# Conditional fetches, a reordered expert stage and a fold on GpSimd in a two-layer tower kernel on one Trainium2 core

### What does this kernel compute?

```python
scores = einsum('btd,de->bte', x, router_w); probs = softmax(scores)
routing_weights, routing_idx = top_k(probs, 2)          # 256 tokens x 2, over 16 experts
routing_weights = routing_weights / sum(routing_weights)
combine = einsum('btk,btke->bte', routing_weights, one_hot(routing_idx, 16))
g = einsum('btd,edf->ebtf', x, gate_w)                  # d = 512, f = 192
u = einsum('btd,edf->ebtf', x, up_w)
expert_out = einsum('ebtf,efd->ebtd', silu(g) * u, down_w)
out = einsum('ebtd,bte->btd', expert_out, combine)
h = h + out
...
x = silu(x_gate) * x_up                                 # last layer, 2048 hidden units
x = fwht(x * SU_dp) / SCALE                             # Walsh-Hadamard over the 2048
x = x @ W_down.T * (Wscale_dp * SCALE)
```

### Which lines change?

- A late block's weights are fetched only if the block is used (`cond`), with three fetches for gate and up in place of one (256, 64 and 64 columns) and two for down; the down weights' second part is fetched as the 64 rows that the expert has. The fetches of a unit's downs are issued after the gates of the next unit.
- Gate columns and up columns of a unit are laid out side by side in PSUM (two matmuls per block and chunk in place of one), so that one `Silu` and one VectorE operation make the hidden rows in place of three, and what told odd from even experts (`row_kinds`, `evod`) goes.
- The row's share is summed by ScalarE (`accum_out`) and the turned hidden rows are copied by ScalarE, both in place of VectorE. `weighted_later` takes fewer waits.
- The second gather comes ahead of the first unit; VectorE's order is written out.
- The fold runs on GpSimd. The folded chunks 8 to 11 are turned at the end of the expert stage in place of in the second attention.
- h is added into the experts' PSUM sum at the start (`sum_begun`); VectorE takes the moments from PSUM, ScalarE copies the sum to h. The warm-up products go from 18 and 4 in front of the rank sums to 12.

```diff
-            return 16 * sum(len(blocks(n)) for n in range(u % 3, u + 1, 3))
+            return 16 * sum(len(blocks(n)) * (1 if n < STATIC else 3) for n in range(u % 3, u + 1, 3))
...
-            return 16 * sum(len(blocks(n)) * (1 if n < STATIC else 2) for n in range(u % 3, u + 1, 3))
+            return 32 * sum(len(blocks(n)) for n in range(u % 3, u + 1, 3))
...
+        def gather_bank(b, half):
+            return bank[6 + half] if b == 1 else bank[1 + 4 * half]
+
+        def share_bank(u):
+
+            return bank[7][:, 0:TILES * P] if u == 1 else bank[6][:, 2 * P:]
...
-                if e % 2:
-                    sp.dma_start(dn_raw(e)[:, 0, :], moe_dn[e // 2][:, 1, :]).then_inc(ld_dn[e // 4 % 3], 16)
-                else:
-                    sp.dma_start(dn_raw(e), moe_dn[e // 2][:, 0:3:2, :]).then_inc(ld_dn[e // 4 % 3], 16)
+                own = slice(e % 2 * HALF, (e % 2 + 1) * HALF)
+                sp.dma_start(dn_raw(e)[:, 0, :], moe_dn[e // 2][:, e % 2, :]).then_inc(ld_dn[e // 4 % 3], 16)
+                sp.dma_start(dn_raw(e)[HALF:P, 1, :], moe_dn[e // 2][own, 2, :]).then_inc(ld_dn[e // 4 % 3], 16)
...
-            for u in range(3, UNITS):
-                chosen = {}
+            any_gu = moe_gu.rearrange("e p k n -> (e p) k n")
+            any_dn = moe_dn.rearrange("e p a n -> (e p) a n")
+            held = {}
+
+            def gates_of_unit(u):
+
                 sp.wait_ge(gu_done, u - 2)
                 for g in blocks(u):
-                    if u == STATIC and g == E:
-                        sp.wait_ge(index_ready, 1)
-                    if u >= STATIC:
-                        chosen[g] = sp.value_load(B["xi"][0:1, g - E:g - E + 1], min_val=0, max_val=E - 1)
-                        sp.dma_start(gu_raw(g), moe_gu.rearrange("e p k n -> (e p) k n")[bass.ds(chosen[g] * P, P)]).then_inc(ld_gu[u % 3], 16)
+                    if g < E:
+                        gate_up_part(g)
                     else:
-                        gate_up_part(g)
+                        at = g - E
+                        held[g] = sp.value_load(B["xi"][0:1, at:at + 1], min_val=0, max_val=E - 1)
+                        used, rows, odd = held["count"] > at, bass.ds(held[g] * P, P), held[g] % 2
+                        to = gu_raw(g)
+                        sp.dma_start(to[:, :, 0:2 * P], any_gu[rows, :, 0:2 * P], cond=used).then_inc(ld_gu[u % 3], 16)
+                        sp.dma_start(to[:, :, 2 * P:2 * P + HALF], any_gu[rows, :, bass.ds(odd * -HALF + (GU - HALF), HALF)],
+                                     cond=used).then_inc(ld_gu[u % 3], 16)
+                        sp.dma_start(to[:, :, 2 * P + HALF:GU], any_gu[rows, :, bass.ds(odd * HALF + 2 * P, HALF)],
+                                     cond=used).then_inc(ld_gu[u % 3], 16)
+
+            def downs_of_unit(u):
+
                 sp.wait_ge(dn_done, u - 2)
                 for g in blocks(u):
-                    if u < STATIC:
+                    if g < E:
                         down_of_expert(g)
                     else:
-                        pair = moe_dn.rearrange("e p a n -> (e p) a n")[bass.ds(chosen[g] // 2 * P, P)]
-                        sp.dma_start(dn_raw(g)[:, 0:1, :], pair[:, bass.ds(chosen[g] % 2, 1), :]).then_inc(ld_dn[u % 3], 16)
-                        sp.dma_start(dn_raw(g)[:, 1:2, :], pair[:, 2:3, :]).then_inc(ld_dn[u % 3], 16)
+                        used, odd, pair = held["count"] > g - E, held[g] % 2, held[g] // 2 * P
+                        sp.dma_start(dn_raw(g)[:, 0:1, :], any_dn[bass.ds(pair, P), bass.ds(odd, 1), :], cond=used
+                                     ).then_inc(ld_dn[u % 3], 16)
+                        sp.dma_start(dn_raw(g)[HALF:P, 1:2, :], any_dn[bass.ds(pair + odd * HALF, HALF), 2:3, :], cond=used
+                                     ).then_inc(ld_dn[u % 3], 16)
+
+            gates_of_unit(3)
+            sp.wait_ge(index_ready, 2)
+            held["count"] = sp.value_load(B["xi"][0:1, E - 1:E], min_val=0, max_val=E - 1)
+            for u in range(STATIC, UNITS):
+                gates_of_unit(u)
+                downs_of_unit(u - 1)
+            downs_of_unit(UNITS - 1)
...
             rsqrt(1, rstd_moe)
+            fold = B["fold"][:]
+            fo = Order(pool, pool_ord)
+
+            def fold_of(g):
+
+                return (down_raw[:, 2 * (g // 4) + 4 * i:2 * (g // 4) + 4 * i + 2, :] for i in range(4))
+
+            def fold_step(n):
+
+                g, step = 4 * (n // 9), n % 9
+                s0, s1, s2, s3 = fold_of(g)
+                if n == 0:
+                    for part in ld_down:
+                        pool.wait_ge(part, 16)
+                    pool.wait_ge(turned, TURNS_FIRST)
+                to, a, b, op = ((fold, s0, s2, ALU.add), (s2, s0, s2, ALU.subtract),
+                                (s0, s1, s3, ALU.add), (s3, s1, s3, ALU.subtract),
+                                (s1, fold, s0, ALU.subtract), (s0, fold, s0, ALU.add),
+                                (fold, s2, s3, ALU.add), (s3, s2, s3, ALU.subtract), (s2, fold, None, None))[step]
+                if step % 2 == 0:
+                    fo.settle()
+                fo.mark(pool.tensor_tensor(to, a, b, op) if step < 8 else pool.tensor_copy(to, a))
+
+            for n in range(18):
+                fold_step(n)
+            fo.settle()
+            pool.sem_inc(fold_done, 1)
...
             def way_back(u):
 
                 act.wait_ge(back_done, u + 1)
                 if u >= 3:
                     act.wait_ge(added, u - 2)
-                act.activation(B["back"][u % 3][:], bank[6][:, 2 * P:].rearrange("p (t n) -> p t n", t=TILES), ACT.Sign
+                act.activation(B["back"][u % 3][:], share_bank(u).rearrange("p (t n) -> p t n", t=TILES), ACT.Sign
                                ).then_inc(back_ready, 1)
+                if u:
+                    act.wait_ge(share_ready, u)
+                act.activation(B["spare"][:], share_bank(u), ACT.Copy, accum_out=B["share"][:, u:u + 1]).then_inc(share_ready, 1)
+
+            def turned_hidden(u):
+
+                act.wait_ge(ht_done, u + 1)
+                if u:
+                    act.wait_ge(dn_done, u)
+                act.copy(B["ht"][:], bank[6][:, 0:2 * P].rearrange("p (c n) -> p c n", c=2)).then_inc(ht_ready, 1)
 
             def gate_silu(u):
                 act.wait_ge(gu_done, u + 1)
                 if u:
                     act.wait_ge(hm_ready, u)
-                act.activation(B["silu"][:], gu_bank(u)[:].rearrange("p (a n) -> p a n", a=4)[:, 0:3:2, :], ACT.Silu
-                               ).then_inc(silu_done, 1)
+                act.activation(B["silu"][:], gu_bank(u)[:, 0:F], ACT.Silu).then_inc(silu_done, 1)
 
             def rows_out_high(u):
 
@@ -629,12 +678,13 @@
             exp(1, B["tops"][:, 6], B["tops"][:, 7])
             act.activation(spare1[:], neg_half[:], ACT.Silu)
             gathered_out(0)
+            gathered_out(1)
+            gate_silu(0)
             way_back(0)
-            gate_silu(0)
-            gathered_out(1)
             way_back(1)
             for u in range(1, UNITS):
                 gate_silu(u)
+                turned_hidden(u - 1)
                 rows_out_high(u - 1)
                 if u + 1 < UNITS:
                     way_back(u + 1)
@@ -642,7 +692,14 @@
                     selected_later(2 + u // 2)
                 if u in (2, 4):
                     gathered_out(1 + u // 2)
+            turned_hidden(UNITS - 1)
             rows_out_high(UNITS - 1)
+
+            def sum_kept(t):
+
+                act.wait_ge(sum_read, t + 1)
+                act.copy(h[:, t, :], tb(t, 0)[:]).then_inc(sum_back, 1)
+
             def xt_whole(n):
 
                 t = n % TILES
@@ -650,7 +707,12 @@
                 act.copy(L["xt"][:, :, t * P:(t + 1) * P], tb(t, XT_BANK[n // 2])[:].rearrange("p (k n) -> p k n", k=KC)
                          ).then_inc(xt_hi_ready, 1)
 
+            turned_back(8)
+            sum_kept(0)
+            turned_back(9)
             act.wait_ge(moe_done, 1)
+            sum_kept(1)
+            turned_back(10)
...
+            def hidden_columns(ap, main):
+
+                both = ap[:, 0:GU].rearrange("p (a n) -> p a n", a=2)
+                return both[:, :, 0:P] if main else both[:, :, P:F]
+
+            def weight_columns(g, k, main):
+
+                if main:
+                    return gu_raw(g)[:, k, 0:2 * P].rearrange("p (a n) -> p a n", a=2)
+                rest = gu_raw(g)[:, k, 2 * P:GU].rearrange("p (a n) -> p a n", a=2)
+                return rest[:, ::-1, :] if g < E and g % 2 == 0 else rest
+
             def gates_and_ups(u):
 
-                pe.wait_ge(xg_ready, 2 * (u // 2) + 2)
+                pe.wait_ge(xg_first, u // 2 + 1)
+                pe.wait_ge(xg_rest, u // 2 + 1)
                 pe.wait_ge(ld_gu[u % 3], gu_loads(u))
                 if u >= 2:
                     pe.wait_ge(hm_ready, u - 1)
```

(205 more changed lines are left out.)

43 lines of the change are left out of this document (9 added, 34 removed).

### Where does the old version spend its time?

The page is one execution under the profiler, slowest core; times in us unless marked ns, Lnnn a source line. Parts: engine busy times, 40 slices in busy tenths (PEclk is TensorE's granted clock), DMA queues, the critical chain, the costliest instruction groups (busy, mean ns, idle before and its releaser), DMA issues.

```text
span 277.6 us, 3996 instructions
## 1 busy us (share of the span) xinstructions
PE 236.7 (85%) x1423; PEld 152.3 (55%) x1423; DVE 196.0 (71%) x416; ACT 105.3 (38%) x161; POOL 9.1 (3%) x37
## 2 busy tenths in 40 slices
PE   8689879988857696498848549999999999999994
PEld 3445554647521252153323124566489999999983
DVE  1988998797583767927764361787767896797893
ACT  2799470353211121121001002526357572554550
POOL 0510000001000000000000010000100000000000
PEclk9999999999995989869988556999999999999999
DMA  6995999996091999999999339900000000000002
GB/s 219 421 406 213 333 375 395 406 413 236 17 409 43 336 410 402 407 404 400 406 418 423 132 86 419 423 19 0 0 2 0 2 0 0 5 0 2 0 0 76
DMA packets 15653, 60.09 MB, mean 216 GB/s; under 512 B 2065, under 2 KB 2321, under 8 KB 13970
## 3 DMA queue, kind: packets, MB, share of 16 engines
q1 hardware_dynamic: 15474, 59.58, 55.1%
q10 hardware_dynamic: 160, 0.26, 0.2%
HBM read 58.79 MB, written 0.52 MB: 214 GB/s over the span
## 4 chain that ended last, share of the span: by engine, by line
PE 60%; DVE 24%; issue 6%; ACT 6%; DMA 3%; SPq 1%; DVEq 0%; ACTq 0%
PE bank L1159 10%; PE bank L993 8%; PE bank L1059 7%; PE bank L1176 5%; PE bank L970 5%; DMA s_big_raw<-att_w 3%; PE bank L768 3%; PE bank L769 3%; PE bank L770 3%; PE bank L835 3%; PE bank L812 3%; PE bank L898 3%; DVE s_big_raw L1712 2%; PE bank L1096 2%; ACT s_side L522 1%
## 5 line engine op out<-in xcount | busy, mean ns | idle before, releaser
L993 PE MATMUL bank<-s_ring,s_ht 128*32 128x512 f32 x124 | 21.7, 803 | 13.9 <-DVE s_ht L1608 13.8
L1159 PE MATMUL bank<-s_xf_hi,s_f_hi 128*128 128x256 f32 x128 | 31.5, 284 | 0.0
L1159 PE MATMUL bank<-s_xf_hi,s_f_lo 128*128 128x256 f32 x128 | 31.4, 283 | 0.0
L970 PE MATMUL bank<-s_ring,s_xg 128*32 128x384 f32 x248 | 23.7, 508 | 5.4 <-issue 4.5
L1159 PEld LDWEIGHTS bank<-s_xf_hi,s_f_hi 128*128 128x128 f32 x128 | 24.5, 191 | 0.8 <-issue 0.5
L1159 PEld LDWEIGHTS bank<-s_xf_hi,s_f_lo 128*128 128x128 f32 x128 | 24.5, 192 | 0.3
L1615 DVE TENSOR_TENSOR s_y_lo<-bank,s_y_hi 128x512 fp32r<-128x512 f32 x8 | 5.5, 692 | 23.6 <-ACT s_y_hi L612 23.6
L1059 PE MATMUL bank<-s_l_raw,s_xt 128*128 128x512 f32 (+1 forms) x48 | 20.1, 573 | 0.8 <-ACT s_xt L650 0.8
L612 ACT CAST s_y_hi<-bank 128x512 fp32r<-128x512 f32 x8 | 4.7, 586 | 41.4 <-PE bank L993 41.4
L1761 DVE TENSOR_TENSOR s_f_lo<-s_ffn_late,s_f_hi 128x1024 fp32r<-128x1024 f32 x12 | 14.7, 1226 | 5.1 <-ACT s_f_hi L661 5.0
L1176 PE MATMUL bank<-s_xf_lo,s_f_hi 128*128 128x256 f32 x128 | 18.0, 283 | 0.0
(11 more groups left out here) (273 smaller groups left out, 468.8 us busy)
## 6 DMA issues: line engine op xcount, KB each, us to landing
s_ring<-moe_gu SPq DMA_DIRECT2D x31, 768.0 KB, 10.1
s_ring<-moe_dn SPq DMA_DIRECT2D x38, 256.0 KB, 8.7
s_ffn_late<-ffn_w SPq DMA_DIRECT2D x3, 2048.0 KB, 13.7
s_big_raw<-att_w SPq DMA_DIRECT2D x4, 1024.0 KB, 8.6
s_big_raw<-down_w SPq DMA_DIRECT2D x4, 1024.0 KB, 8.0
s_ring<-moe_dn SPq DMA_DIRECT2D x8, 512.0 KB, 12.8
s_l_raw<-l_w SPq DMA_DIRECT2D x1, 2560.0 KB, 14.1
s_ffn_first<-ffn_w SPq DMA_DIRECT2D x1, 2048.0 KB, 18.5
```

The costliest lines, as they stand in the source:

```text
L970: last = pe.matmul(gu_bank(u)[rows, 0:GU], B["xg"][u // 2 % 2][:, k, at:at + CAP], gu_raw(g)[:, k, :], start=(k == 0), stop=(k == KC - 1))
L993: last = pe.matmul(bank[7][rows, :], B["ht"][:, c, rows], rest_raw(g) if c else dn_raw(g)[:, 0, :], start=(c == 0), stop=(c == 1))
L1159: pe.matmul(tb(j, n)[:, 0:TOK], M[w][j][:, k, n * P:(n + 1) * P], M["xf_hi"][:, k, :], start=(w == "w_hi" and k == 0), stop=False)
```

### What were the times without the change?

| | before |
|---|---|
| time, median of 3 (lowest to highest) | 278.07 us (277.61 to 278.38) |
| the profiled execution: its own time / its span | 279.35 us / 277.6 us |
| busy PE / DVE / ACT / POOL | 236.7 / 196.0 / 105.3 / 9.1 us |
| granted TensorE clock, mean | 0.931 of full speed |
| moved by DMA | 60.09 MB |
| fetches of gate and up weights (moe_gu) | 31, 768 KB each |
| fetches of down weights (moe_dn) | 38 of 256 KB and 8 of 512 KB |
| first and last expert gate matmul (L970) start | 72.0 and 146.0 us |
| first and last expert down matmul (L993) start | 85.0 and 157.5 us |
| fold on DVE (L1712) | 1.13 to 1.24 us for 128x1024, first at 103.37 us |

### What was predicted before the run?

The prediction took the expert stage to be bound by its weight fetches (DMA engines full at 422 GB/s). Terms of -15.5 in the stage and -1.4, -2.7 and -1.5 behind it sum to -21.1, so 257 us, range 249 to 268.

### Faster or slower?

Change in run time: +7.1%.

The changed kernel takes 297.88 us (296.73 to 299.39) where the kernel before took 278.23 in the same comparison: a ratio of 1.0709, 95% interval 1.0651 to 1.0766. The span of the profiled execution is 297.4 us, after 277.6.

What follows compares the result with a forecast made beforehand.

Steps and rivals of the forecast that it cites:

- relief for VectorE: Expert stage: VectorE's lighter work (share, hidden rows, copies and fold gone) takes perhaps 2 us more off the early units.
- its danger: GpSimd's 18 folds, at 6.5 us each from about 75 us, end at 192; turns wait, about 300 us; slower: chance 0.05.
- then the engines set the pace: Expert stage: seven steps of 8.06 us in place of ten-microsecond ones end it 13.5 us earlier; 15.5 with VectorE's lighter work.
- fewer bytes: Late blocks' fetches: six or seven of 1.28 MB fall away, 0.13 MB of each used one; some 9 MB, about 21 us.
- short pieces and skipped fetches: Expert stage's late fetches: if costly, they would only shrink the gain, to about 268 us.
- The dropped adds on VectorE: Behind the expert stage: the add on VectorE goes for two tiles, 0.70 each, 1.4 us less.
- The first attention products: Behind the expert stage: 7.43 us at clock 0.50; turns ahead should keep the clock up, 1.5 us less.
- the turns of folded chunks 9 to 11: Behind the expert stage: these turns, 2.72 us on a full PE, move into a gap, 2.7 us less.
- fastest unit: Expert stage of the kernel before: its fastest unit has 8.06 us between its down products, taken as the engines' pace.

### Why was the prediction wrong?

Forecast were 257 us, 21 below the kernel before; measured are 297.88, 19.7 above it (ratio 1.0709, interval 1.0651 to 1.0766).

**The main cause: GpSimd's fold holds up VectorE's routing.** The prediction booked the fold's move to GpSimd as relief for VectorE, at no cost, and as a danger only if GpSimd took over 6.5 us an operation, so that its result came too late. It took 2.3 to 2.8 us an operation and was through at 107 us, long before the turns that need it, the first at 183.2. That the forecast named about 300 us for its danger is chance: the time came, the way to it did not. The cost lies elsewhere: while GpSimd worked, most of VectorE's operations on 128x32 numbers with both inputs in SBUF took 1.8 to 2.4 us in place of 0.19. They are the top-two search, the selection and the routing weights, each behind the one before, and the first gate product waited for the last of them and for a copy behind it. The stretch from ScalarE's second high part of the scaled rows to the first gate product grew from 8.5 to 33.2 us.

This is shown from both sides: with the fold alone put back on VectorE the changed kernel took 270.4 us, 27.5 less, and that stretch 9.5 us; with the fold alone moved to GpSimd the old kernel took 301.92, 23.5 more than 278.44, and the stretch 31.8 us. With the fold on GpSimd but begun behind the routing the changed kernel took 283.3 us: about half the cost went, and the rest moved to VectorE's operations for the late blocks (the blocks for what exceeds 32 rows of an expert).

The Trainium skill, "SBUF — State Buffer", section "SBUF: two separate sides", says that the two engines share one pair of ports as an exclusive lock, which a GpSimd operation that reads SBUF holds to its end against a VectorE operation with two SBUF inputs or in a two-port mode. The trace agrees with that rule: such operations went from 0.19 to about 2.1 us and ended where GpSimd's ended, those that began just as one ended kept 0.19, and so did the operations with a PSUM operand beside them. For GpSimd's own price, the Trainium skill, "GPSIMD Engine Reference", section "3.1 Elementwise — side-by-side cycle accounting", measures a two-input float32 add on GpSimd at 1.96 times VectorE's time. The trace agrees: 2.34 us for the first fold step against 1.13 to 1.24 us on VectorE.

**The step "then the engines set the pace" failed.** With fewer bytes the expert stage was to end 15.5 us earlier; it got 4.6 us shorter (89.0 to 84.4). Fewer bytes there were, even more than reckoned: 8 blocks skipped, not 6 or 7, and 11.4 MB less, not 9. But the next limit was not TensorE. It was SyncE's queue, which now issues five conditional fetches for a late block: 3.3 to 4.8 us for a used block's gate and up weights, 2.04 for an unused one's. From 109.3 us to 171.2 the chain stands in that queue nearly without a break, and the last unit, which fetches nothing, still waits for it. With one conditional fetch in place of three for gate and up the changed kernel took 280.3 us, 17.6 less; on top of the fold put back, 16.8 less (270.4 to 253.6). How much of these is issue time and how much the transfer of short pieces is not fully parted: the first is shown where nothing is moved (2.04 us a block down to 0.71), the second where every block is fetched in pieces without a condition (280.4 us; full DMA engines at about 250 GB/s, where whole pieces moved at 422). The forecast named short pieces and skipped fetches, put nothing for them into its sum and allowed at most 11 us (268 in place of 257). The Trainium skill, "DMA: Bandwidth & Descriptors", section "Specifications", wants at least 512 B a piece for line rate; the 64-column pieces are 256 B, and the trace agrees with about 250 GB/s in place of 422.

**Behind the stage the size came nearly as forecast, one term of it did not.** The forecast was 5.6 us; the stretch got 4.4 us shorter, 44.1 to 39.7. The dropped adds on VectorE were to give 1.4 and gave 1.5. The first attention products were to give 1.5 by a higher clock and went from 7.43 us at a granted clock of 0.50 to 5.30 at 1.00, 2.1 less; a turn behind them, 0.86 us, is gone too. But the turns of folded chunks 9 to 11, booked at 2.7 us, gave 0.2: TensorE had made them while VectorE formed the products that come next, and without them it waits for these (9.79 us from the attention products ahead of that place to those behind it, 9.61 after). The row that the forecast read as these turns is that of chunks 12 to 14, which stayed. So the near hit of this part is in part luck.

**Not in the forecast: 4.1 us ahead of the routing.** A fetch of the last layer's down weights, which TensorE waits for, comes later; from 50 to 60 us the DMA moves 323 GB/s where it moved 410, at full engines in both. The experts' down weights ahead of it are now fetched partly as 64 rows; that these are the cause was not tried. In five runs with the same fetches this came to between 1.5 and 5.9 us.

**What was right under it, and what was luck.** With both causes away, fold on VectorE and one fetch for gate and up, the kernel takes 253.6 us, 0.9123 of the kernel before (0.9053 to 0.9193). That this lies near the 257 forecast is in part luck, as the terms are other ones: in the profiled executions the expert stage got 22.7 us shorter (89.0 to 66.3) where 15.5 was forecast, since units that nothing held up came 6.4 us apart, and not the 8.06 taken as the engines' pace from the "fastest unit" (in the kernel before, the last unit, of three blocks, had itself followed after 6.6); the part behind it gave 4.4 and not 5.6; and 3.9 us were lost ahead of it. The two costs are 44.3 us together, and turned a gain of 25 us into a loss of 20.

### What carries over to other kernels?

Before moving work to an idle GpSimd, look at what VectorE does in the same time, not only at when GpSimd will be done: tiny VectorE operations on SBUF tensors that wait for one another can each grow to the length of one GpSimd operation, as here from 0.19 to about 2.1 us. When fetches are cut up or made conditional, add up the issuing queue's time per block, skipped ones too (2.04 us here), and compare it with the pace of the engines; and price short pieces by their packets, not their bytes. Before booking the time of work that is moved off the critical path, look at what another engine does beside it: it may have filled a wait. When a profile shows an engine busy, compare the mean of one operation with its mean elsewhere: here VectorE was 99% busy with operations of which most take about 0.19 us alone.

### What did the runs show of the hardware that was not expected?

- VectorE's hold-up is recorded as its busy time: 9.86 of 10 us from 90 to 100 us for seven operations.
- It hits operations with one large tensor too: a tensor_scalar on 128x128 float32, with its scalars read from columns, took 2.4 to 2.5 us beside GpSimd and 0.34 us alone; the reductions (0.19 us) and operations with a PSUM operand beside GpSimd were not held.
- A skipped fetch keeps the queue: its own record is 0.12 us, but three with what SyncE does between them took 2.04 us a block, and one alone 0.71 us.
- What the hold-up costs changes with how the operations fall: the same three VectorE operations took 0.19, 0.96 and 0.18 us in one execution and 2.39, 2.29 and 2.40 in that of another kernel, whose routing began 1.8 us later.
